# Four residual buffers, a later low part, twelve early projection sums and sixteen closing down tiles in an attention and gated-FFN layer on eight cores

## What was changed

RES has four buffers in place of two. Two of them lie where Q is kept, which is split by halves; their first load waits until the scores that read the half are made. Buffers go to chunks as 0, 1, 2, 0, 1, 2, 3, 0. `normalize(n-2)` is moved behind the softmax and `z_high(n)` of step n on ScalarE; `x_low` and `turn_x` are done for chunk n-3 in place of n-2, behind the half weight. Twelve p units in place of ten come ahead of the last x block. The fourth down block closes with 16 tiles per bank in place of 8. The reciprocal standard deviation of the closing norm is made by VectorE, with the same ten small operations, in place of GpSimd. Two tiles of F in place of one are loaded between two loads of ACC. The homes of the F tiles are permuted.

```diff
--- before.py
+++ after.py
@@ -44,7 +44,7 @@
 SLOT0 = {0: 0, 1: 0, 2: 4, 3: 4}
 SIDE = {0: 1, 1: 0, 2: 0, 3: 1}
 
-NPFIRST = 10
+NPFIRST = 12
 UNITS = [u for d in range(DC) for u in (("x", 0, d), ("k", 0, d))]
 UNITS += [("v", 0, d) for d in range(DC)]
 UNITS += [("x", 1, d) for d in range(DC)]
@@ -77,12 +77,16 @@
 JOBS = [(m, ic) for ic in range(2, IC) for m in range(2)]
 
 NHOME = 20
-NCOUTER = 8
-D_ORDER = list(range(NCOUTER, IC)) + list(range(NCOUTER))
+
+NC = [8, 8, 8, 16]
+D_ORDER = [list(range(n, IC)) + list(range(n)) for n in NC]
+NI = [IC - n for n in NC]
+DT0 = [sum(NI[:q]) for q in range(4)]
+RBUF = [0, 1, 2, 0, 1, 2, 3, 0]
+RUSE = [RBUF[:n].count(RBUF[n]) + 1 for n in range(8)]
 NLOAD = IC - NHOME
 NFR, NRAW, NOUT = 5, 4, 20
 NEARLY = NOUT - 16
-NIOUT = IC - NCOUTER
 
 
 def build_program():
@@ -129,8 +133,8 @@
     WQA = at("WQA", [128, DC, 512], F16, KV_OFF + 32 * KB)
     WQB = at("WQB", [128, DC, 512], F16, KV_OFF + 48 * KB)
     Q_OFF = KV_OFF + 64 * KB
-    Q1 = at("Q1", [128, 4, 1024], F16, Q_OFF)
-    Q2 = at("Q2", [128, 4, 1024], F16, Q_OFF + 8 * KB)
+    Q1 = [at(f"Q1_{h}", [128, 4, 512], F16, Q_OFF + 8 * h * KB) for h in range(2)]
+    Q2 = [at(f"Q2_{h}", [128, 4, 512], F16, Q_OFF + (8 * h + 4) * KB) for h in range(2)]
     R = Q_OFF + 16 * KB
     WKA = at("WKA", [128, DC, 512], F16, R)
     WKB = at("WKB", [128, DC, 512], F16, R + 16 * KB)
@@ -145,7 +149,8 @@
     P32 = [at(f"P32_{i}", [128, 512], F32, R + 2 * i * KB) for i in range(4)]
     P12 = [at(f"P12_{i}", [128, 1024], F16, R + (8 + 2 * i) * KB) for i in range(4)]
     PT = [at(f"PT{i}", [128, 8, 128], F16, R + (16 + 2 * i) * KB) for i in range(NPT)]
-    RES = [at(f"RES{i}", [128, D], F32, R + (32 + 8 * i) * KB) for i in range(2)]
+    RESB = [at(f"RES{i}", [128, D], F32, f) for i, f in enumerate((R + 32 * KB, R + 40 * KB, Q_OFF + 8 * KB, Q_OFF))]
+    RES = [RESB[b] for b in RBUF]
     XHL = at("XHL", [128, 2 * D], BF16, R + 48 * KB)
     XH, XL = XHL[:, 0:D], XHL[:, D:2 * D]
     Z32 = at("Z32", [128, 512], F32, R + 56 * KB)
@@ -160,8 +165,9 @@
           [at("GB", [128, D], BF16, R + 112 * KB), at("UB", [128, D], BF16, R + 116 * KB)]]
     SG = [at(f"SG{i}", [128, 512], F32, R + (16 + 2 * i) * KB) for i in range(2)]
     FF = [at(f"FF{i}", [128, 512], F32, R + (20 + 2 * i) * KB) for i in range(2)]
-    FHOME = [at(f"FH{i}", [128, 2, 1024], BF16, Q_OFF + 4 * i * KB if i < 4 else R + (32 + 4 * (i - 4)) * KB)
-             for i in range(NHOME)]
+    FHOME = [at(f"FH{i}", [128, 2, 1024], BF16, f) for i, f in enumerate(
+        [R + (64 + 4 * i) * KB for i in range(8)] + [R + (32 + 4 * i) * KB for i in range(8)] +
+        [Q_OFF + 4 * i * KB for i in range(4)])]
     FR = [at(f"FR{i}", [128, 2, 1024], BF16, f) for i, f in
           enumerate((R + 24 * KB, R + 28 * KB, R + 108 * KB, R + 112 * KB, R + 116 * KB))]
 
@@ -204,8 +210,8 @@
     s_ztr = [sem(f"z_turned{i}") for i in range(2)]
     s_P, s_res, s_ln, s_xn, s_xl, s_xt = (sem("out_proj_done"), sem("resid_added"), sem("ln_stats"), sem("normed"),
                                           sem("normed_lo"), sem("normed_turned"))
-    s_r = [sem(f"resid_in{i}") for i in range(2)]
-    s_xst = [sem(f"normed_out{i}") for i in range(2)]
+    s_r = [sem(f"resid_in{i}") for i in range(4)]
+    s_xst = [sem(f"normed_out{i}") for i in range(4)]
     s_ws = [sem(f"weight_in{i}") for i in range(3)]
     s_q, s_G, s_U, s_sg, s_fu, s_F = (sem("weight_rounded"), sem("gate_done"), sem("up_done"), sem("silu_done"),
                                       sem("f_made"), sem("f_split"))
@@ -216,7 +222,7 @@
     s_fl = [sem(f"f_in{i}") for i in range(NFR)]
     s_dsc, s_accin = sem("down_scale_in"), sem("normed_in")
     s_ln2, s_y, s_yv, s_out = sem("ln2_stats"), sem("y_made"), sem("y_last_half"), sem("y_out")
-    s_mv, s_mv2 = sem("ln_moments"), sem("ln2_moments")
+    s_mv = sem("ln_moments")
 
     def need(e, s, v):
         if v > 0:
@@ -285,11 +291,11 @@
         for n in range(NCHUNK):
             for k in AHEAD[n]:
                 turn_p(k)
-            if n >= 2:
-                turn_x(n - 2)
+            if n >= 3:
+                turn_x(n - 3)
             turn_z(n)
-        turn_x(NCHUNK - 2)
-        turn_x(NCHUNK - 1)
+        for n in range(NCHUNK - 3, NCHUNK):
+            turn_x(n)
 
         def load_ws(j):
             m, ic = JOBS[j]
@@ -307,7 +313,7 @@
                 e.wait_ge(s_q, len(JOBS))
             else:
                 e.wait_ge(s_dq, t - NRAW + 1)
-            e.dma_start(out=RAW[t % NRAW][:], in_=down_d[hq, D_ORDER[ix]]).then_inc(s_raw[t % NRAW], 16)
+            e.dma_start(out=RAW[t % NRAW][:], in_=down_d[hq, D_ORDER[hq][ix]]).then_inc(s_raw[t % NRAW], 16)
 
         for j in range(3):
             load_ws(j)
@@ -360,15 +366,16 @@
 
         def scores(n):
             lq = LQ[n]
-            qs = slice(lq * 128, lq * 128 + 128)
+            qh = lq // 4
+            qs = slice(lq % 4 * 128, lq % 4 * 128 + 128)
             for g in range(NGR[n]):
                 gi = G0[n] + g
                 need(e, s_exp, gi - 3)
                 k0, k1 = 2 * g, min(2 * g + 2, lq + 1)
                 w = 256 * (k1 - k0)
                 for oc in range(4):
-                    e.matmul(BANK[gi % 4][:, 0:w], Q1[:, oc, qs], KV[:, k0:k1, oc * 256:oc * 256 + 256], start=oc == 0, stop=False)
-                    mm = e.matmul(BANK[gi % 4][:, 0:w], Q2[:, oc, qs], KV[:, k0:k1, 1024 + oc * 256:1024 + oc * 256 + 256],
+                    e.matmul(BANK[gi % 4][:, 0:w], Q1[qh][:, oc, qs], KV[:, k0:k1, oc * 256:oc * 256 + 256], start=oc == 0, stop=False)
+                    mm = e.matmul(BANK[gi % 4][:, 0:w], Q2[qh][:, oc, qs], KV[:, k0:k1, 1024 + oc * 256:1024 + oc * 256 + 256],
                                   start=False, stop=oc == 3)
                 mm.then_inc(s_S, 1)
 
@@ -447,8 +454,8 @@
             return FR[(hq * NLOAD + i - NHOME) % NFR]
 
         for hq in range(4):
-            for ix in range(NIOUT):
-                t, i = hq * IC + ix, D_ORDER[ix]
+            for ix in range(NI[hq]):
+                t, i = hq * IC + ix, D_ORDER[hq][ix]
                 e.wait_ge(s_dq, t + 1)
                 if i < NHOME:
                     e.wait_ge(s_F, SEQ_NO[(i, 1)] + 1)
@@ -468,11 +475,11 @@
                 mm.then_inc(s_Dt, 1)
             for c in range(8):
                 cs = slice(c * 128, c * 128 + 128)
-                for ix in range(NIOUT, IC):
+                for ix in range(NI[hq], IC):
                     t = hq * IC + ix
                     if c == 0:
                         e.wait_ge(s_dq, t + 1)
-                    f = FHOME[D_ORDER[ix]]
+                    f = FHOME[D_ORDER[hq][ix]]
                     e.matmul(BANK[c][:], f[:, 0, cs], WD[t % NOUT][:], start=False, stop=False)
                     mm = e.matmul(BANK[c][:], f[:, 1, cs], WD[t % NOUT][:], start=False, stop=ix == IC - 1)
                 mm.then_inc(s_Dc, 1)
@@ -486,6 +493,21 @@
         e.tensor_tensor(raw, raw, m, ADD)
         e.drain()
         return e.tensor_tensor(out, raw, m, SUB)
+
+    def rstd_of(e, mv, out_rstd, out_nmr):
+        e.drain()
+        e.tensor_scalar(VE, mv[:, 1:2], EPS, None, ADD)
+        e.drain()
+        e.tensor_scalar(YR.bitcast(I32), VE.bitcast(I32), -0.5, RSQRT_MAGIC, MUL, ADD)
+        e.tensor_scalar(NH, VE, -0.5, None, MUL)
+        for _ in range(3):
+            e.drain()
+            e.tensor_scalar(TR, YR, YR, NH, MUL, MUL)
+            e.drain()
+            e.tensor_scalar(YR, TR, 1.5, YR, ADD, MUL)
+        e.drain()
+        e.tensor_copy(out_rstd, YR)
+        return e.tensor_scalar(out_nmr, mv[:, 0:1], YR, -1.0, MUL, MUL)
 
     def vector_program(e):
         def biases():
@@ -548,8 +570,7 @@
                     e.scalar_tensor_tensor(KV[:, s0:s0 + 4, 1024 + k0:1152 + k0], KV[:, s0:s0 + 4, k0:k0 + 128], WB_S,
                                            T4[c][:].rearrange("p (s k)->p s k", s=4), MUL, ADD).then_inc(s_split, 1)
                 else:
-                    qs = slice((blk - 1) * 512, blk * 512)
-                    e.scalar_tensor_tensor(Q2[:, c, qs], Q1[:, c, qs], PA_S, T4[c][:], MUL, ADD).then_inc(s_split, 1)
+                    e.scalar_tensor_tensor(Q2[blk - 1][:, c, :], Q1[blk - 1][:, c, :], PA_S, T4[c][:], MUL, ADD).then_inc(s_split, 1)
 
         units = lambda kind, blk, r: [unit((kind, blk, d)) for d in r]
         for d in range(DC):
@@ -623,8 +644,8 @@
             e.scalar_tensor_tensor(Z2, Z1, PA_S, Z32[:], MUL, ADD).then_inc(s_z2, 1)
 
         def resid_norm(n):
-            r = RES[n % 2]
-            e.wait_ge(s_r[n % 2], 16 * (n // 2 + 1))
+            r = RES[n]
+            e.wait_ge(s_r[RBUF[n]], 16 * RUSE[n])
             for k, g in enumerate(PJ_ORDER):
                 gs = slice(512 * g, 512 * g + 512)
                 e.wait_ge(s_P, 4 * n + k + 1)
@@ -637,7 +658,7 @@
 
         def x_low(n):
             e.wait_ge(s_xn, n + 1)
-            e.tensor_tensor(XL, RES[n % 2][:], XH, SUB).then_inc(s_xl, 1)
```

(89 more changed lines are left out.)

## The computation

```python
Q = x @ WQ.T + bQ                      # x: (4, 2048, 2048)
K = (x @ WK.T + bK).reshape(b, t, 4, 128)
V = (x @ WV.T + bV).reshape(b, t, 4, 128)
K = jnp.tile(K, (1, 1, R, 1)).reshape(b, t, 2048)   # R = 4
V = jnp.tile(V, (1, 1, R, 1)).reshape(b, t, 2048)
scores = jnp.einsum('btd,bsd->bts', Q, K)           # causal mask, one head of 2048
attn = softmax(where(causal, -inf, scores)) / sqrt(128)
x = _layernorm(x + (attn @ V) @ proj)
# FFN, weights rounded to float8_e4m3fn first, I = 6144
gate = silu((x @ gate_w) * gate_scale)
fuse = gate * ((x @ up_w) * up_scale)
x = _layernorm(x + (fuse @ down_w) * down_scale)
```

## Baseline

| quantity | value |
|---|---|
| time before, median of 3 | 2574.18 us (2561.72 to 2575.39) |
| time of the profiled execution | 2564.28 us |
| its span (core 0, the slowest) | 2562.7 us |
| spans of the 8 cores | 2541.0 to 2562.7 us |
| mean granted TensorE clock | 0.975 to 0.979 |
| TensorE matmul busy | 2419.3 us (94%) |
| VectorE busy | 1562.1 us (61%) |
| ScalarE, GpSimd busy | 226.0 us, 74.1 us |
| TensorE busy from 355 to 540 us (attention chunks) | 116.74 us of 185, clock 0.78 |
| TensorE busy from 1932 to 1960 us (start of the down product) | 15.49 us of 28, clock 1.00 |

### Its profile

One profiled execution on the slowest core, in us unless ns is written; L12 is line 12 of the kernel. 1 busy time (PEld: TensorE's weight loads), 2 busy tenths in 40 slices (PEclk: granted clock), 3 DMA queues, 4 the chain that ended last, 5 costly groups with the idle time before them and its releaser, 6 DMA issues.

```text
span 2562.7 us, 30719 instructions; the slowest of 8 cores (2541.0 to 2562.7 us)
## 1 busy us (share of the span) xinstructions
PE 2419.3 (94%) x11056; PEld 1087.3 (42%) x11056; DVE 1562.1 (61%) x2078; ACT 226.0 (9%) x326; POOL 74.1 (3%) x226
## 2 busy tenths in 40 slices
PE   8999776589999999999999999999998999999996
PEld 3444332234444444444444444444443444444442
DVE  7765566327566566566566566556567494784852
ACT  3132032210000000000000000000000000000002
POOL 0000001110000000000000000000000000000003
PEclk9999887799999999999999999999999999999998
DMA  9877656652122112223222222222169356274463
GB/s 247 226 212 216 186 129 165 152 144 99 66 69 96 67 66 90 75 82 101 97 91 99 99 91 99 99 91 99 50 209 314 122 170 221 78 240 142 125 212 131
DMA packets 161877, 343.77 MB, mean 134 GB/s; under 512 B 71984, under 2 KB 72032, under 8 KB 145088
## 3 DMA queue, kind: packets, MB, share of 16 engines
q1 hardware_dynamic: 139168, 245.41, 32.4%
q10 hardware_dynamic: 17568, 68.69, 7.7%
q0 software_dynamic: 4992, 27.72, 3.3%
HBM read 290.91 MB, written 35.65 MB: 127 GB/s over the span
## 4 chain that ended last, share of the span: by engine, by line
PE 79%; DMA 7%; DVE 5%; issue 4%; POOLq 2%; ACT 1%; DVEq 1%; POOL 0%; SPq 0%; ACTq 0%
PE BANK L441 26%; PE BANK L440 26%; PE BANK L466 11%; PE BANK L467 11%; PE BANK L476 2%; PE BANK L477 2%; DMA STG<-wq 2%; DMA STG<-x_t 1%; DMA prj_sc<-PSPL 1%; DMA FR<-f_sc 1%; DMA STG<-prj 1%; PE BANK L399 1%; PE BANK L400 1%; POOLq L870 1%; DVEq L527 1%
## 5 line engine op out<-in xcount | busy, mean ns | idle before, releaser
L680 DVE SCALAR_TENSOR_TENSOR FF<-BANK,USC,SG 128x512 f32<-128x512 f32 x96 | 71.8, 748 | 487.6 <-PE BANK L441 487.6
L466 PE MATMUL BANK<-WD,FR 128*128 128x512 bf16 x896 | 339.6, 379 | 12.5 <-DMA FR<-f_sc 12.5
L467 PE MATMUL BANK<-WD,FR 128*128 128x512 bf16 x896 | 339.6, 379 | 0.0
L440 PE MATMUL BANK<-XT,GA 128*128 128x512 bf16 x768 | 291.1, 379 | 0.0
L441 PE MATMUL BANK<-XT,GA 128*128 128x512 bf16 x768 | 291.1, 379 | 0.0
L440 PE MATMUL BANK<-XT,UA 128*128 128x512 bf16 x768 | 291.1, 379 | 0.0
L441 PE MATMUL BANK<-XT,UA 128*128 128x512 bf16 x768 | 291.1, 379 | 0.0
L440 PE MATMUL BANK<-XT,GB 128*128 128x512 bf16 x768 | 291.1, 379 | 0.0
L441 PE MATMUL BANK<-XT,GB 128*128 128x512 bf16 x768 | 291.1, 379 | 0.0
L440 PE MATMUL BANK<-XT,UB 128*128 128x512 bf16 x768 | 291.1, 379 | 0.0
L441 PE MATMUL BANK<-XT,UB 128*128 128x512 bf16 x768 | 291.1, 379 | 0.0
(11 more groups left out here) (126 smaller groups left out, 2867.2 us busy)
## 6 DMA issues: line engine op xcount, KB each, us to landing
FR<-f_sc ACTq DMA_DIRECT2D x112, 512.0 KB, 4.6
RAW<-down SPq DMA_DIRECT2D x192, 256.0 KB, 3.9
WS<-gate SPq DMA_DIRECT2D x47, 1024.0 KB, 5.0
WS<-up SPq DMA_DIRECT2D x47, 1024.0 KB, 5.0
STG<-x_t SPq DMA_DIRECT2D x64, 256.0 KB, 5.6
STG<-wq SPq DMA_DIRECT2D x64, 256.0 KB, 5.0
STG<-prj SPq DMA_DIRECT2D x64, 256.0 KB, 4.6
f_sc<-FR SPq DMA_DIRECT2D x28, 512.0 KB, 2.6
```

Source lines behind the costliest of these rows:

```text
L440: e.matmul(bank[:], lw, XT[:, k0:k0 + 4, d * 128:d * 128 + 128], start=d == 0, stop=False)
L466: e.matmul(BANK[c][:], f[:, 0, cs], WD[t % NOUT][:], start=ix == 0, stop=False)
L467: mm = e.matmul(BANK[c][:], f[:, 1, cs], WD[t % NOUT][:], start=False, stop=False)
L680: e.scalar_tensor_tensor(ff[:], BANK[2 * (sq % 4) + 1][:], USC[:, ic:ic + 1], SG[sq % 2][:], MUL, MUL).then_inc(s_fu, 1)
```

## Timing with the edit

The edit saved 1.4% of the run time.

The changed kernel took 2530.75 us (median of four executions); the kernel before, with one more run beside it, 2567.95 us. The ratio is 0.9863, with a 95% interval of 0.9832 to 0.9893: 1.4% faster, a small gain that is clear of the noise. The profiled execution took 2533.54 us, with spans of 2510.7 to 2532.0 us on the 8 cores.

The account below looks back on a forecast made before the run. The prediction took the kernel as bound by TensorE, so only its gaps count. Gains of 20 us (chunks), 9 us (down product) and 12 us (tail) sum to 41 us off 2574: predicted 2531 us, range 2509 to 2551.

Parts of the forecast that it names:

- the start, 2574 us: Time from which the prediction took off its 41 us, with the lower profiled time pulling it slightly down.
- The chain through GpSimd's deviation: Attention chunks: ScalarE's 141.6 us wait holds VectorE's adds and TensorE; the chain leaves most steps, counted as 20 us.
- The single XHL: Attention chunks: XHL sets about 17 us per chunk, 21 with a softmax; third FFN product starts near 543, not 565.
- the strongest counter-case of the prediction: Late low part, turns 12 us or more and starved last key phase give 2578 us; same 0.05, slower 0.02.
- the loads of ACC (the normed rows): Down product: ACC loads delay F tiles by 12.5 us; spread over twice the tiles 3 or 4, so 9 us won.
- With 16 closing tiles the banks finish 6.9 us apart: Tail: VectorE's deviation fits between banks and the last bank needs about 6 us, so 12 us are won.
- The two early sums of proj rows: Ahead of the attention chunks: they delay the last x block, but the sums end at the same time; no change.

## Afterwards

### Why the prediction was right, and which of its terms were off

The forecast was 2531 us (2509 to 2551) with a sum of 41 us from three gains and a change put at nothing; measured were 2530.75 us and 37 us between the medians, 31 us between the traces. The main cause of the gain lies in two places. The attention chunks were 15.5 us shorter: four residual buffers by themselves gave 8.3 us, with the turns (the DMA transposes into the FFN's input) down from 10 or 11 us to 7 or 8; the norm behind the softmax gave 7.0 us more, as it halved TensorE's wait for VectorE's adds. The tail was 12.2 us shorter, since the last banks finish further apart. Loads of F tiles gave most of the remaining 4.9 us. The sum was about 10 us too large, and the start, 2574 us, about 6 us above the 2567.95 us that the kernel before has as its median with the later run, and 16 us above the median of its 14 later comparable executions, 2558.2 us. That the time matched to 0.25 us is luck: two errors cancel.

**The chain through GpSimd's deviation holds each step, and the change takes it away: 20 us.** Right in part, and 4.5 us too large. In the trace of before ScalarE waited 141.6 us for the deviation; after the change it waited for the turn instead, 102.6 us, as forecast. With the old order and two buffers put back in the changed kernel, the chunk stage went from 235.1 back to 250.4 us. The prediction gave order and buffers one mechanism; all four combinations were run:

| chunk stage, us | 2 residual buffers | 4 residual buffers |
|---|---|---|
| old order | 250.4 | 242.1 |
| new order | 290.3 | 235.1 |

The new order with two buffers makes the kernel slower than before (ratio 1.0054, 1.0017 to 1.0092): VectorE's adds wait 95.5 us for residual rows that can be loaded only behind the later low part. Buffers alone gave 8.3 us, order on top of them 7.0. The forecast chain explains only the second. With four buffers and the old order ScalarE still waits 133.1 us for GpSimd's deviation and TensorE 54.6 us for the adds; what fell there is TensorE's wait for the turned Z, from 19.4 to 10.0 us, as the turns ahead of Z on the queue took 7 to 8 us in place of 10 to 11. The new order brought the wait for the adds down to 23.2 us, as the prediction said, but the wait for the turned Z up to 26.1 us. Of the stage's 15.5 us, 10.0 are idle time of TensorE (78.3 to 68.3 us) and 3.9 are shorter matmul time (175.1 to 171.2 us), with a mean granted clock of 0.85 in place of 0.83.

**The single XHL, the buffer between norm and turn, then sets the pace, with turns of 9.8 us: the last chunk's projection ends near 500 us, the eighth turn lands near 541, and the third FFN product, which needs it, starts near 543.** On core 0 the projection ended at 513.4 us, the turn landed at 547.5 and the product started at 547.9. The pace was right in kind, as the product did wait for the last turn, 6.9 us. The term that was off is the length of a turn. Two of the eight took 16.2 and 22.0 us, 18.6 us over the forecast for both; these two turns started 27.5 and 30.5 us ahead of the next one, where 17 to 21 was forecast. The other five steps took 14.4 to 17.4 us, which took back about half of the delay. The long ones have a cause that the change made itself. Low part n used to release only the turn, while the load of residual rows waited for the store; now the store is long done, and both are released by the same semaphore, the load 0.43 and 0.49 us behind the turn:

```profile
432.00:444.00 12.00, 9.15 (x36) 3.96 (x36) 6.68 (x14) 0.00 (x0) 0.77 (x2) 0.79 1.18 91
```

This is a stretch of the changed kernel's core 0 inside the 22.0 us turn (columns: us, busy time of PE, PEld, DVE, ACT, POOL, granted clock, DMA share, GB/s). The DMA engines are busy throughout and move 91 GB/s; the same engines moved 324 GB/s at a share of 1.00 while the F and ACC tiles came in. With each load held back until the turn had landed, no turn took over 12.0 us, the chunk stage fell from 235.1 to 220.6 us and the kernel to 0.9787 of before (0.9727 to 0.9848). So the strongest counter-case of the prediction, turns of 12 us or more beside residual traffic, was half true: it came in two steps and cost 14.5 us of what the chunks could have given, but did not undo the gain. Against the old order with four buffers, 242.1 us, where no turn took over 11.4 us, the new order is worth 21.5 us with the loads held back, and only 7.0 us as the change was made.

The Trainium skill, "DMA: Bandwidth & Descriptors", section "🎯 Rules for kernel authors", says of a DMA transpose: "A transpose next to ordinary DMAs needs nothing". That is said of what must be waited for so that the data are right. For time the measurement decides: with a load released beside it the turn took 16.2 and 22.0 us on core 0, and 13.1 to 22.0 us over the eight cores, where the turns of the changed kernel otherwise took 6.7 to 12.9.

**At the start of the down product the loads of ACC (the normed rows) delay the tiles of F; spread out they cost 3 or 4 us in place of 12.5: 9 us.** Right in direction, half the size. The waits fell from 9.6 to 6.1 us as a mean of the cores, and the FFN stage from 1966.2 to 1961.3 us; with one F tile between two ACC loads again they were 9.7 and 1967.1 us. The 12.5 us that the forecast took was that of the slowest core, and the spread loads keep the DMA engines at a share of 1.00 for longer, at the same rate of about 325 GB/s. So the amount of bytes seems to be a limit as well as their order; that was not tried.

**With 16 closing tiles the banks finish 6.9 us apart and VectorE's deviation fits in between: 12 us.** Right: the tail went from 23.8 to 11.6 us. Spacing carries it. With 16 closing tiles and the deviation still on GpSimd the tail was 13.2 us; with eight and the deviation on VectorE it was 25.2 us, since VectorE needs 5.3 us for each row block and the banks then come 3.45 us apart. A serial chain of 4.85 us (GpSimd) or 5.3 us (VectorE) is hidden behind 6.9 us of matmuls and piles up behind 3.45.

The deviation is eleven operations (not ten) on one element for each partition, which took 0.14 to 0.27 us each on VectorE. The Trainium skill, "VectorE: DVE Perf Modes", section "⚠️ The TRN2 errata — SBUF-src ops pay a fixed extra latency per instruction", says that such an instruction pays a fixed cost whatever its size. This trace agrees: a subtraction of 2048 elements for each partition took 2.29 us and an addition of 512 took 0.69, which leaves about 0.16 us at no elements (an estimate from these two), near the 0.14 to 0.27 us of one element. From the first to the last of the eleven it was 2.7 us.

**The two early sums of proj rows delay the last x block, but the sums end at the same time: no change.** Right within what can be seen. TensorE's wait at the last x block grew from 0.8 to 14.0 us on core 0, and its wait of 12.7 us ahead of the first scores went away. The first row maximum started at 312.6 us before and at 313.9 us after; the kernel with ten sums had 305.3, the others with twelve 307.7 to 309.2. The scatter between executions is as large as any effect.

### What to carry to other kernels

When a slow chain is taken out of a loop, look at what the last link releases: here one instruction now frees a transpose and a large load at once, and the two side by side cost 14.5 us, about as much as the change had won in that stage. Reordering and buffering act on each other: here the buffers alone gave 8.3 us, while the order alone made the stage 39.9 us longer. So test the four combinations before one of them is given the credit. At the end of a kernel, count the time for one tile's epilogue chain and give the matmuls between two tiles at least that long; here the move of the chain to another engine gave 1.6 us once that was so, and nothing before.

### What the runs showed of the hardware

In the kernels before and after the change, a DMA transpose of 1 MB from SBUF to SBUF took 7 to 13 us alone or with a load issued just ahead of it, and 13.1 to 22.0 us with a 1 MB load from GpSimd's queue issued 0.26 to 0.49 us behind it (the longest of each core 18.7 to 22.0 us). The loads suffer too: up to 20.1 us on core 0, where those of its chunk stage took 6.5 to 8.6 us before. The distance alone does not decide it: two loads issued 1.5 and 2.0 us behind the third turn left it at 10.7 us, but with two residual buffers and the new order a load 1.1 to 1.5 us behind the second turn came with 12.6 to 16.8 us. What sets the length was not tried further.
